# Joined output-projection, norm and MLP stages in a four-layer cross-attention kernel, with the third layer's keys and queries handled earlier or in smaller pieces

### What is the reference?

```python
# layer 0: two cross-attentions (16 heads of 128, layer norm ahead of each), then
h = layer_norm(x); x = x + gelu(h @ w_fc1 + b_fc1) @ w_fc2 + b_fc2
# layers 1 and 3 (keys and values from context and x, 16 heads of 16)
q = latents @ q_w + q_b;  kv = concat([ctx, latents]) @ kv_w + kv_b
attn_out = attention(q, kv, mask) @ out_w + out_b + latents
out = gelu(rmsnorm(attn_out) @ mlp_w1 + mlp_b1) @ mlp_w2 + mlp_b2;  x = out + latents
# layer 2 (32 query heads of 8 on 8 key heads, keys and values from the context alone)
q = x @ Wq + bq;  k = ctx @ Wk + bk;  v = ctx @ Wv + bv
x = layer_norm(attention(q, k, v, mask) @ Wo + bo + x) * gamma + beta
```

### What does the change do?

The output projection, the RMS norm and the MLP of layers 1 and 3 become one stage (`project_and_mlp`); the layer norm and the MLP of layer 0 become one (`norm_and_mlp`). The two 512-token halves are handled separately in them: the MLP's first hidden groups need only the first half's `h_hi` and `h_lo`. The bias row is added to the residual on GpSimd ahead of the tail (`add_row`), the output weights are loaded in the attention, and half of the copies out of PSUM move to ScalarE. Layer 2's keys are computed, split and stored in layer 1's MLP stage; layer 2's front stores one of four query pieces and reads back the first half of the first batch's queries, and the other pieces are stored in the attention. The tail of layer 2 (`project_out`, `final_norm`) and `pair_projections` of layer 3 become one stage (`scale_and_projections`), in which two groups of context keys and four tiles of context values are computed between the output products and the turning of the normed tokens. In the diff, lines that were removed are left out where a function was rewritten.

```diff
+class WideKeys:
+
+    def __init__(self, st, front, banks, whole, room):
+        self.front, self.core, self.nc, self.banks = front, front.core, front.nc, banks
...
+    def keys(self, pe, half):
+        KW, core = self.front.KW, self.core
+        for kt in range(KT):
+            mm = self.nc.tensor.matmul(self.ps(half), core.wkv[:, kt, 0:KW], core.cT[:, kt, self.cols(half)],
+                                       start=(kt == 0), stop=(kt == KT - 1))
+        mm.then_inc(self.k_done, 1)
...
+    def store(self, sp):
+
+        for part, (kept, slots) in enumerate(((self.hi, (0, 2)), (self.lo, (1,)))):
+            sp.wait_ge((self.hi_done, self.lo_done)[part], 2)
+            for half in range(2):
+                for n in slots:
+                    sp.dma_start(self.front.k_stack[:, n, :, self.cols(half)], kept[:, half].bitcast(F32)
+                                 ).then_inc(self.front.k_stored, 16)
 
 
...
+def norm_and_mlp(core, scale, offset, w1, b1, w2, b2, gelu, next_layer):
+
+    nc = core.nc
+    with core.stage("m0") as st:
+        w = MlpBuffers(st, core, w1)
+        z = type("Semaphores", (), {n: st.sem(n) for n in LayerNorm.SEMS + Mlp.SEMS})
+        y_ps, h_ps = st.psum("y_ps", [P, 4, 512]), st.psum("h_ps", [P, 4, 512])
+        mlp = Mlp(st, core, z, w, h_ps, y_ps, b1, w2, b2, gelu)
+        norm = LayerNorm(st, core, w, scale, offset, 1.0, z,
+                         (mlp.normed_room(), st.sb("flat", [P, 2 * KT, T // 2]), y_ps))
...
             @block.tensor
             def _(pe):
+                for half in range(2):
+                    norm.turn(pe, half)
+                    mlp.hidden(pe, n)
             @block.scalar
             def _(act):
+                for t in range(2):
+                    norm.normalise_scalar(act, t)
+                norm.high(act, 0)
+                norm.flat_early(act, 0)
+                norm.high(act, 1)
+                w.prepare_scalar(act, z, range(1))
+                for t in range(4, 6):
+                    norm.normalise_scalar(act, t)
+                norm.high(act, 2)
+                norm.high(act, 3, flat=2)
+                w.prepare_scalar(act, z, range(1, 2))
                 for n in range(2 * FT):
+                    mlp.activate(act, n)
                     if 2 <= n < 6:
+                        mlp.w2_high(act, n - 2)
+                    if n == 10:
+                        core.split_high(act, z.next_in, z.next_hi)
 
             @block.vector
             def _(dve):
...
+    def copy_first_unit(self, sp):
+        c, z = self.c, self.z
+        sp.wait_ge(z.qk_lo, self.first_k)
+        for j in range(4):
+            self.early.load_head(c, sp, 0, j, self.q_st[:, 0], self.k_st[:, 0], z.first_in, "k")
+        sp.wait_ge(z.qk_lo, self.first_q)
+        for j in range(4):
+            self.early.load_head(c, sp, 0, j, self.q_st[:, 0], self.k_st[:, 0], z.first_in, "q")
+        sp.wait_ge(z.first_in, c.UNIT)
+        sp.wait_ge(z.stored, 4 * 16)
...
+    def group(self, pe, g):
+        core, (is_k, m, src, half) = self.core, self.groups[g]
+        wait(pe, self.z.qk_lo, g - 3)
+        if src or not is_k:
+            pe.wait_ge(self.z.x_lo_done, KT * (half + 1))
+        parts = (self.x_hi, self.x_lo) if src or not is_k else (core.c_hi, core.c_lo)
+        rows, cols = slice(m * P, (m + 1) * P), slice(half * 512, (half + 1) * 512)
+        for kt in range(KT):
...
+class WideQueries:
+
+    GROUPS = [(m, half) for half in range(2) for m in range(KT)]
+
+    def __init__(self, st):
+        self.hi, self.lo = [st.sb(n, [P, 3, T // 2], F32R) for n in ("q_hi", "q_lo")]
+
+    def store(self, front, sp, g, parts, part, sem):
+        m, half = self.GROUPS[g]
+        heads = front.q_stack.rearrange("g j n d t -> (g j) n d t")
+        out = heads[P // front.c.HD * m:P // front.c.HD * (m + 1), :, :, half * 512:(half + 1) * 512]
+        for n in ((0, 1), (2,))[part]:
+            sp.dma_start(out[:, n], parts[part].bitcast(F32)).then_inc(sem, 16)
+
...
+def wide_projections(core, c, weights, front, q_late, q_st, k_st, v_st, mask):
+
+
+    nc, ins, L, KW = core.nc, core.ins, c.layer, front.KW
+    with core.stage(f"p{L}") as st:
...
             @block.sync
             def _(sp):
+                sp.wait_ge(front.k_stored, 6 * 16)
+                load_keys(c, sp, front.k_stack, k_st, 0, z.first_in)
+                load_mask(core, sp, mask, 0, z.mask_in)
+                weights.load_row(sp, c.bo, z.row_in)
+                for part in range(2):
+                    sp.wait_ge((z.q_hi, z.q_lo)[part], 1)
+                    q_late.store(front, sp, 0, (high(0), low(0)), part, z.q_stored)
+                sp.wait_ge(z.q_stored, 3 * 16)
+                load_queries(c, sp, front.q_stack, q_st, 0, slice(0, c.NQ // 2), z.first_in)
+                sp.wait_ge(z.mask_in, 16)
+                sp.wait_ge(z.first_in, 16 * 8)
 
             @block.tensor
             def _(pe):
...
         o_ps, x_ps = ox_ps[:, 0], ox_ps[:, 1]
         names = ("s_done", "max_done", "below_done", "t_done", "exp_done", "o_done", "o_out", "x_done", "rden_done",
-                 "x_out")
+                 "x_out", "out_in")
         z = type("Semaphores", (), {n: st.sem(n) for n in names})
-        batch_in = st.slot_sems("batch_in", B)
+        batch_in, q_stored = st.slot_sems("batch_in", B), st.slot_sems("q_stored", 3)
 
         with nc.Block() as block:
             @block.sync
             def _(sp):
-                load_queries(c, sp, q_stack, q_st, 0, slice(NQ // 2, NQ), batch_in[0])
-                for b in range(1, B):
-                    load_keys(c, sp, k_stack, k_st, b, batch_in[b])
-                    load_queries(c, sp, q_stack, q_st, b, slice(0, NQ), batch_in[b])
+                def store(g):
+                    for part in range(2):
+                        q_late.store(front, sp, g, (q_late.hi[:, g - 1], q_late.lo[:, g - 1]), part, q_stored[g - 1])
+
+                store(1)
+                load_mask(core, sp, mask, 1, batch_in[1])
+                sp.wait_ge(q_stored[0], 3 * 16)
+                load_queries(c, sp, front.q_stack, q_st, 0, slice(NQ // 2, NQ), batch_in[0])
+                load_keys(c, sp, front.k_stack, k_st, 1, batch_in[1])
+                load_queries(c, sp, front.q_stack, q_st, 1, slice(0, NQ), batch_in[1])
+                for g in (2, 3):
+                    store(g)
+                for b in range(2, B):
+                    load_mask(core, sp, mask, b, batch_in[b])
+                    load_keys(c, sp, front.k_stack, k_st, b, batch_in[b])
+                for g in (2, 3):
+                    sp.wait_ge(q_stored[g - 1], 3 * 16)
+                for b in range(2, B):
+                    load_queries(c, sp, front.q_stack, q_st, b, slice(0, NQ), batch_in[b])
+                weights.load(sp, c.wo, z.out_in)
...
@@ -2024,6 +2088,9 @@
             @block.gpsimd
             def _(pool):
                 core.clear_used(pool)
+                pool.wait_ge(unit_in[1], c.UNIT + 4 * 16)
+                pool.wait_ge(unit_in[2], c.UNIT)
+                weights.add_row(pool, a_tok, z.row_loaded)
 
...
                         late.load_head(c, sp, 3, first - 7, *slots[0], unit_in[2])
+                    if first == 11:
+                        weights.load_row(sp, c.bo, z.row_loaded)
+                        weights.load(sp, c.wo, z.out_in)
                 rounds(body)
+                sp.wait_ge(z.out_in, 16 + (core.load_projections(sp, 2, z.out_in) if L == 1 else 0))
 
             @block.scalar
             def _(act):
...
+    def add_row(self, pool, dst, row_in):
+
+        pool.wait_ge(row_in, 16)
+        for t in range(TT):
+            self.nc.gpsimd.tensor_tensor(dst[:, t], self.core.x[:, t], self.row[:], ALU.add)
+
+
...
+    def product(self, pe, t):
+        if t % 4 == 0:
+            pe.wait_ge(self.z.copied_dve, t // 4 + 1)
+            pe.wait_ge(self.z.copied_act, t // 4 + 1)
+        wait(pe, self.z.y_out, t - 3)
+        for kt in range(KT):
+            mm = self.nc.tensor.matmul(self.y_ps[:, t % 4, 0:D], self.oT[:, kt, t * P:(t + 1) * P],
+                                       self.weights.w[:, kt], start=(kt == 0), stop=(kt == KT - 1))
+        mm.then_inc(self.z.y_done, 1)
+
+    def add(self, dve, t):
+        dve.wait_ge(self.z.y_done, t + 1)
+        self.nc.vector.tensor_tensor(self.dst[:, t], self.y_ps[:, t % 4, 0:D], self.dst[:, t], ALU.add
+                                     ).then_inc(self.z.y_out, 1)
+
+    def observe(self, dve, t):
+        dve.wait_ge(self.z.y_out, t + 1)
+        observe(self.core, dve, self.dst, t, self.z)
...
+def project_and_mlp(core, c, o_all, weights, dst, scale, w1, b1, w2, b2, gelu, wide=None, y=None):
+
...
+        out = ProjectOut(core, c, o_all, weights, dst, z, mlp.early_room(), t_ps, h_ps)
+        keys = WideKeys(st, wide, h_ps, st.sb("k_f", [wide.KW, 2, T // 2]),
+                        [mlp.second_half_room(f) for f in (4, 2)]) if wide else None
```

(201 more changed lines are left out.)

1086 lines of the change are left out of this document (512 added, 574 removed).

### Where does the old version spend its time?

One profiled execution on the slowest core, in us unless ns is written; L12 is line 12 of the kernel. 1 busy time (PEld: TensorE's weight loads), 2 busy tenths in 40 slices (PEclk: granted clock), 3 DMA queues, 4 the chain that ended last, 5 costly groups with the idle time before them and its releaser, 6 DMA issues. The chain is left out here.

```text
span 1360.8 us, 27452 instructions
## 1 busy us (share of the span) xinstructions
PE 1222.3 (90%) x9144; PEld 1008.0 (74%) x9144; DVE 984.0 (72%) x2228; ACT 724.9 (53%) x1644; POOL 491.9 (36%) x638
## 2 busy tenths in 40 slices
PE   5999999999799999998699699869599977699969
PEld 5999999998699999997598355558377756455558
DVE  5778888778788788887564588474488865689464
ACT  5666566566666567666532277341166632177441
POOL 4744554453654454442240000030199940000030
PEclk9999999999899999999799599879799997699889
DMA  5111001100311110100305873020760013874020
GB/s 177 47 32 33 22 17 31 31 24 0 106 32 32 32 31 23 31 15 0 98 1 107 106 83 40 13 79 2 210 124 2 2 52 74 126 80 57 13 66 32
DMA packets 55406, 70.90 MB, mean 52 GB/s; under 512 B 6696, under 2 KB 47404, under 8 KB 52976
## 3 DMA queue, kind: packets, MB, share of 16 engines
q1 hardware_dynamic: 53704, 65.83, 23.3%
q10 hardware_dynamic: 1600, 3.76, 1.0%
HBM read 46.79 MB, written 8.13 MB: 40 GB/s over the span
## 5 line engine op out<-in xcount | busy, mean ns | idle before, releaser
L993 ACT ACTIVATE a_prob<-a_s_ps,a_negmax 128x257 f32<-128x257 f32 x256 | 119.0, 476 | 93.6 <-DVE a_negmax L1075 93.6
L2085 DVE TENSOR_REDUCE s_mx<-s_s_ps 128x2 f32<-128x1024 f32 x128 | 151.9, 1211 | 18.3 <-PE s_s_ps L2130 18.0
L2070 ACT ACTIVATE s_probT<-s_st_ps 128x512 f32<-128x512 f32 x256 | 132.2, 606 | 56.3 <-PE s_st_ps L2144 54.0
L934 POOL TENSOR_TENSOR x_v_hi<-a_v_sum,x_one 128x512 fp32r<-128x512 f32 x60 | 63.2, 1053 | 244.5 <-DVE a_v_sum L1064 244.4
L1874 POOL TENSOR_SCALAR s_below<-s_masked,s_mx 128x256 f32<-128x256 f32 x256 | 117.8, 480 | 28.8 <-DVE s_mx L1902 28.0
L605 POOL TENSOR_TENSOR rstd<-base,power 128x4 f32<-128x4 f32 x4 | 4.0, 1009 | 334.4 <-DVE base L622 334.4
L1090 DVE TENSOR_TENSOR a_pT_lo<-a_t_ps,a_pT_hi 128x512 fp32r<-128x512 f32 x128 | 88.2, 689 | 37.3 <-ACT a_pT_hi L1006 35.6
L1075 DVE TENSOR_REDUCE a_negmax<-a_s_ps 128x2 f32<-128x514 f32 x128 | 87.0, 688 | 23.8 <-PE a_s_ps L1136 23.7
L1902 DVE CUSTOM_DVE_ANT_0 s_masked<-s_s_ps,l_mask 128x256 f32<-128x256 f32 x256 | 90.7, 421 | 15.7 <-PE s_s_ps L1939 15.7
L1006 ACT ACTIVATE a_pT_hi<-a_t_ps 128x512 fp32r<-128x512 f32 x128 | 76.6, 599 | 46.8 <-PE a_t_ps L1190 43.2
L1134 PE MATMUL a_s_ps<-x_k_hi,x_q_hi 128*128 128x258 f32 x256 | 74.7, 292 | 11.2 <-ACT a_prob L993 5.4
(11 more groups left out here) (293 smaller groups left out, 4047.2 us busy)
## 6 DMA issues: line engine op xcount, KB each, us to landing
a_wo_raw<-L_xattn_wo SPq DMA_DIRECT2D x16, 256.0 KB, 3.4
x_wqk_raw<-L_xattn_wq SPq DMA_DIRECT2D x31, 128.0 KB, 2.3
x_wqk_raw<-L_xattn_wk SPq DMA_DIRECT2D x31, 128.0 KB, 2.3
x_wv_raw<-L_xattn_wv SPq DMA_DIRECT2D x15, 256.0 KB, 3.2
l_k_st<-k_second SPq DMA_DIRECT2D x12, 256.0 KB, 9.3
l_k_st<-k_stack SPq DMA_DIRECT2D x16, 192.0 KB
l_q_st<-q_stack SPq DMA_DIRECT2D x12, 192.0 KB
x_vbias<-L_xattn_bias_v SPq DMA_DIRECT2D x2, 1024.0 KB, 7.1
```

Source lines behind the costliest of these rows:

```text
L993: nc.scalar.activation(prob[:, n % 2, qt, 0:NK], s_ps[:, n % 2, qt, 0:NK], ACT.Exp, bias=negmax[:, n % 2, qt:qt + 1], accum_out=den[:, n % ...
L2070: nc.scalar.activation(probT[:, third % 2, n // 4, n // 2 % 2, n % 2], st_ps[:, u % 3], ACT.Exp, scale=c.scale).then_inc(z.exp_done, 1)
L2085: nc.vector.tensor_reduce(mx[:, i % 2, qt, a::2], s_ps[:, n % 2], AX.X, ALU.max).then_inc(z.max_done, 1)
```

### What were the times without the change?

| | before |
|---|---|
| median of 3 runs | 1364.05 us (1360.95 to 1368.05) |
| the profiled execution | 1362.59 us, span 1360.8 us |
| TensorE busy | 1222.3 us (90%) |
| VectorE busy | 984.0 us (72%) |
| ScalarE busy | 724.9 us (53%) |
| GpSimd busy | 491.9 us (36%) |
| mean granted TensorE clock | 0.939 |

### What was predicted before the run?

TensorE was taken to wait for chains through VectorE, GpSimd, stage boundaries and DMA, not to lack work. Gains 11 + 11 + 4 + 14 + 10 = 50 us, less 3 us: 1364 - 47 = 1317 us, range 1302 to 1333 us.

### What happened to the run time?

The edit saved 4.2% of the run time.

The changed kernel takes 1306.92 us (median; 1300.48 to 1310.95), against 1363.16 us for the kernel before beside it: a ratio of 0.9578, 95% interval 0.953 to 0.9627. The profiled execution took 1308.49 us, its span 1306.7 us. TensorE's instruction count is unchanged; it is busy for 93% of the span instead of 90%.

What follows compares the result with a forecast made beforehand.

Steps and rivals of the forecast that it cites:

- layer 0's term: Layer 0's norm: it leaves its stage boundary and the second half out of the way, 4 us gained.
- the loss taken off for contention: VectorE and GpSimd working on SBUF at once while the weights' low parts are made: 3 us taken back.
- The tails of layers 1 and 3: Statistics behind each tile, no bias pass, MLP weights loaded early, only the first half needed: 11 us less in each.
- Layer 2's front: Ahead of layer 2's attention: it should begin 14 us sooner.
- both reasons named: Layer 2's front: one stored query quarter and keys already in DRAM, together 14 us sooner.
- Layer 3's projections: Layer 3's front: first unit's copies start about 10 us sooner; this chain, not TensorE, limits the gain to 10 us.
- The way to end slower: Layer 2's attention: moved query pieces and masks starve it or halve TensorE's clock, over 50 us, 1375 us; slower 0.02.

### Why was the prediction right?

The prediction was 1317 us (1302 to 1333 us) by a sum of gaps that get shorter, and 1306.9 us was measured: right in direction and in most of the mechanism, 10 us short in size. No term was given to TensorE's clock, layer 0's term was too small, and of the loss taken off for contention about two thirds can be found.

**The main cause.** TensorE's matmuls are the same 9144; what shrank most are its waits at four joins of stages and in layer 2's front. These five parts carry -55.0 us of the -54.1 us of span: TensorE's idle time in them fell by 45.7 us (69.9 to 24.2 us), and its busy time by 9.2 us (229.9 to 220.7 us), with a higher mean granted clock in each part, as 0.88 and then 1.00 in layer 1's tail. By part the gain is layer 0's norm and MLP 7.1 us, layer 1's tail (output projection, norm and MLP) 12.1 us, layer 2's front 15.5 us, layer 2's tail with layer 3's projections 10.6 us, layer 3's tail 9.7 us. Undoing single parts gives time back: loading the first MLP weights late in layers 1 and 3 cost 20.1 us (1327.0 us), putting layer 2's keys back in its front 9.7 us (1316.7 us), waiting for both halves of the tokens 8.4 us (1315.3 us), the bias pass back on VectorE 5.3 us (1312.3 us), storing all query pieces first 4.2 us (1311.1 us). The changed kernel's four runs spread over 10.5 us, so the last two are shown by the lengths of their parts and not by the medians. Layer 0's join, the statistics taken behind each tile, the early load of the output weights and the copies moved to ScalarE were not undone singly.

**The tails of layers 1 and 3: 11 us each predicted, 12.1 and 9.7 us measured.** Right in the way up to the MLP. From the first output turning to the first hidden product the way fell by 11.7 us in layer 1 (25.5 to 13.9 us) and by 12.1 us in layer 3 (25.7 to 13.6 us). The early load of the weights is the condition for all of it: with it late, the tails took 72.5 and 71.1 us, about as in the kernel before (73.4 and 70.8 us). The prediction did not see the clock behind the gap. In layer 3 the first hidden products start after two waits of TensorE, 1.6 and 1.8 us, and their first 4 us run at a granted clock of 0.57, where the kernel before had 1.00 over that MLP; the MLP there is 2.5 us longer, 47.6 against 45.1 us, 1.1 us of it the second turning and about 1.6 us the clock (4.4 us for the first twelve products instead of 2.8 us). In layer 1 layer 2's key products fill the same gap, and the clock stays at 1.00. How the clock falls here is in part chance: with the work taken out of TensorE's hole ahead of layer 3, which leaves layer 3's tail as it is, the same twelve products ran at 1.00 behind waits of 1.5 and 1.8 us, and the tail took 59.4 instead of 61.1 us; and the kernel before had 0.50 in the first 4 us of layer 1's MLP.

**Layer 2's front: 14 us predicted, 15.5 us measured.** Right, and both reasons named count: with all query pieces stored first the front is 5.3 us longer, with the keys made, stored and read back in it 11.3 us. These two are no division of the 15.5 us, as the order of that second kernel is not that of the kernel before. There the first query stores went out ahead of the key reads, and the second ones behind them, though the last piece was ready by 964.3 us:

```profile
960.20 1.80 SPq L1739 DMA_DIRECT2D q_stack<-p_q_hi  x2
...
963.58 3.86 SPq L1692 DMA_DIRECT2D l_k_st<-k_stack  x4
967.49 1.16 SPq L1739 DMA_DIRECT2D q_stack<-p_q_hi  x2
```

The two traces divide the 15.5 us by time: the first query store is issued 13.0 us behind the front's start before and 6.0 us after (7.0 us), the first query read 10.6 us and 6.0 us behind that store (4.6 us), and the attention begins 8.9 us and 5.0 us behind that read (3.9 us). Of the 7.0 us, 3.6 us are the key products that stood ahead of the queries'.

**Layer 3's projections: 10 us predicted, 10.6 us measured.** The forecast took the copies of layer 3's first unit of heads, and not TensorE, for the limit. Right. The copies of the first unit start when four key groups are ready and took 22.8 us before and 23.1 us after, and the attention starts 2.2 us behind them in both. They start 27.7 us behind layer 2's attention instead of 38.6 us. The forecast also had context work fill TensorE's 14.4 us hole, without a gain of its own, and it had little: with the context keys and values taken out of the hole the kernel took 1307.0 us and this part 52.9 us, against 50.7 to 53.0 us in five kernels with the hole filled; the wait behind the projections was 4.9 instead of 10.2 us. The gain lies in the chain of additions, statistics and scaling: from the first output turning to the first turning of the normed tokens it is 17.4 us and was 27.2 us. Which step of it gained how much is shown for one only: with the bias pass back on VectorE this part was 3.3 us longer.

**Layer 0: 4 us predicted, 7.1 us measured.** The term was too small. From the first turning to the first hidden product the way fell from 12.0 to 6.5 us, and the wait of TensorE at the start of the old MLP stage was alone 5.6 us:

```profile
PE m_h_ps L1411 <- PEq L458: 5.6, 1, 5.6
```

Part of the second half's splitting now runs beside the first hidden products. The other 1.6 us came in the MLP, at a granted clock of 0.98 against 0.94. No run undid this join.

**The 3 us taken off for VectorE and GpSimd working on SBUF at once: it came, and up to 2.2 us of it lie where TensorE waits.** In the kernel before, four normalisations on VectorE took 1.33 us each while GpSimd made the weights' low parts:

```profile
890.22 5.32 DVE L626 TENSOR_SCALAR r_normed<-a_o_all,rstd 128x256 f32<-128x256 f32 x4 [1.12 <-POOL rstd L605]
```

```profile
890.15 4.71 POOL L1357 TENSOR_TENSOR w_w_lo<-w_w_raw,w_w_hi 128x1024 fp32r<-128x1024 f32 x2
```

In the changed kernel they are ScalarE's, and most of what VectorE does beside GpSimd in 871.2 to 873.6 us keeps its speed:

```profile
871.83 0.42 DVE L2326 TENSOR_TENSOR a_k_high<-m_h_ps,a_k_high 128x256 f32<-128x256 f32 x1
872.28 0.43 DVE L164 BATCH_NORM_STATS2 stats<-a_k_high 128x6 f32<-128x256 f32 x1
```

```profile
871.17 2.50 POOL L1296 TENSOR_TENSOR m_w_lo<-m_w_raw,m_w_hi 128x512 fp32r<-128x512 f32 x2 [37.36 <-ACT m_w_hi L1291]
```

Other steps do not. The squaring of the means, with two SBUF operands, is slowed in layer 1 and in layer 3, a step of the variance in layer 2's norm, and a splitting of hidden values in layer 1's MLP:

```profile
873.03 0.66 DVE L2454 TENSOR_TENSOR m_msq<-mv 128x4 f32<-128x4 f32 x1
...
1077.95 0.93 DVE L2573 TENSOR_SCALAR base<-mv 128x4 f32<-128x4 f32 x1
...
1249.29 0.78 DVE L2454 TENSOR_TENSOR m_msq<-mv 128x4 f32<-128x4 f32 x1
...
888.62 4.28 DVE L1393 TENSOR_TENSOR m_hid_lo<-parts_o_all,m_hid_hi 128x512 fp32r<-128x512 f32 x1
```

Without GpSimd at work, the first three take 0.17 us and the last 0.68 us. The 0.6 us lost in layer 3 lie ahead of the normalisation that TensorE waits for; in layer 1 TensorE was busy meanwhile. The 0.8 us in layer 2's norm lie in the chain to the copies of layer 3's first unit. Behind the 4.28 us TensorE waited 0.8 us, in two pieces, for the hidden values. Together that is up to 2.2 us of the 3; no run took the contention away.

The Trainium skill, page "GPSIMD Engine Reference", section "1. Specifications", has the SBUF interfaces shared with VectorE, with contention for VectorE instructions in a 2-port performance mode or with two SBUF inputs. The trace agrees: the addition above reads one operand from PSUM and the statistics one from SBUF, at 0.42 and 0.43 us, while the squaring took 0.66 us against 0.17 us, and the f32 scaling from SBUF to SBUF took 1.33 us, against 0.37 us in layer 0's norm (0.73 us for two). With layer 2's keys put back in its front, one subtraction of two SBUF operands beside GpSimd's bias additions took 4.64 us, against 0.69 us in the changed kernel, where the bias row lands later.

**The way to end slower, a layer 2 attention starved or at half clock,** did not come: it took 126.7 us against 125.8 us, at a granted clock of 0.97 in both, though three query pieces and three masks now pass in it.

The sum was 50 us less 3 us, 47 us; measured were 56.2 us between the medians. The five parts' 55.0 us already hold what the contention cost, so 8.0 us of the excess of 9.2 us lie in them, 3.1 us of it in layer 0; the other 1.2 us lie outside, within the scatter. The forecast speaks of gaps that get shorter, and the gaps gave 45.7 us; the 9.2 us less of busy time, at a higher clock, were in no sentence of it. That this is as much as the excess is chance in part, since the terms were lengths that hold both waits and work.

### What carries over to other kernels?

At a join of two stages, look for the load that an in-order engine meets first: it holds work that has nothing to do with it, and here one late load ate the whole gain of two joined tails. Filling a hole of TensorE pays only if TensorE or its clock sets what comes next; where a DMA chain ended last, the filled hole gained 2.2 us at most and moving what feeds the chain gained 10.6 us. Where data goes through DRAM and back, store and read back only the piece that the next loop starts on, and keep other round trips off its queue.

### What did the runs show of the hardware that was not expected?

In layer 1's tail without key products, two waits of TensorE of 1.5 to 1.8 us each were followed by a granted clock of 0.50 for the first twelve hidden products (5.3 us), while the same stretch with the gap filled had 1.00 in all three kernels that run it unchanged (2.8 us for the twelve). So the key products, twice 1.9 us, gave back about as much as they took: the tail with them was 61.3 us, without them 62.0 us.

The fall is not certain. Layer 3's tail has two such waits. In the four kernels that run it unchanged, the first 4 us behind them had a granted clock of 0.57, 0.57, 0.66 and, in the kernel with the work taken out of TensorE's hole, 1.00:

```profile
1254.00:1258.00 4.00, 4.00 (x22) 3.41 (x23) 0.43 (x1) 3.36 (x6) 0.00 (x0) 1.00 0.18 57
```

A single trace of such a tail is therefore worth 1.7 us either way (59.4 and 61.1 us).

Nine more stores of 256 KB ahead of the first query read, in the kernel with all query pieces stored first, put off layer 2's attention by 5.3 us. At the 253 GB/s that the DMA engines moved in 960 to 970 us of the kernel before, their 2.4 MB alone would be 9.3 us; they passed while the pieces were being made.
